# Gated cross-attention and FP4 feed-forward on one core: seven pairs of gate and up and all of down turned by DMA, layer norm sums by ScalarE, another order of work up to tile 6

## The diff under test

Of the 11 pairs of gate and up, pairs 4 to 10, and the four blocks of down, are no longer turned by TensorE. Once such a block is quantised, ScalarE copies its high part to fp16, GpSimd subtracts that from the fp32 values to make the low part, and the DMA queue moves both parts through its transpose into the weights. The parts lie in bytes that are free by then, so each has waits for its space. The fp16 weights get another layout: 128 columns of one 128-row block stand together for each of the four (or eleven) slices of the contracted dimension, so a matmul of 512 columns reads four runs of 128. ScalarE makes the sums of the layer norms (a sum, a small scaling, a sum of squares about the mean) that VectorE made with `bn_stats` and `bn_aggr`; GpSimd does one small operation more for each. For tiles 1 to 3 the normalised x lies in a bank of PSUM until it is rounded. The fixed lists of all engines are reordered up to tile 6.

```diff
-        wgu_hi = sb("wgu_hi", [P, KD, 2 * HID], F16)
+        wgu_hi = sb("wgu_hi", [P, 2 * KH, KD, P], F16)
-        wd_hi = wd[:, 0:KH * D].rearrange("p (k n) -> p k n", k=KH)
+        wd_hi = wd[:, 0:KH * D].rearrange("p (r k n) -> p r k n", r=KD, k=KH)
...
+        MOVED = 4
+        FIRST_MOVED = range(MOVED, MOVED + TILES)
+        LAST_MOVED = range(MOVED + TILES, NPAIR)
...
+            def move_gu(j):
+                done = gu_first if j in FIRST_MOVED else gu_last
+                for made, part, to in ((gu_high_part, moved_high(j), wgu_hi), (gu_low_part, moved_low(j), wgu_lo)):
+                    w.wait_ge(made, j - MOVED + 1)
+                    n = 2 // moves_of(j)
+                    for i in range(moves_of(j)):
+                        at = gu_at(2 * j + i)
+                        e.dma_start_transpose(to[:, at:at + n, :, :].rearrange("p n k c -> p (n k) c"),
+                                              part[:, i * n * D:(i + 1) * n * D]).then_inc(done, 16)
+            def move_down(r):
+                w.wait_ge(val_mm, CT)
+                w.wait_ge(d_high_part, r + 1)
+                e.dma_start_transpose(wd_hi[:, r, :, :], down_high_part(r)).then_inc(d_moved, 16)
+                w.wait_ge(d_low_part, r + 1)
+                e.dma_start_transpose(wd_lo[:, r, :, :], down_low_part(r)).then_inc(d_moved, 16)
...
+            def gu_low_of(j):          # GpSimd
+                w.wait_ge(gu_high_part, j - MOVED + 1)
+                w.wait_ge(gu_q, j + 1)
+                e.tensor_tensor(moved_low(j), chunk(j)[0], moved_high(j), ALU.subtract).then_inc(gu_low_part, 1)
+            def gu_high_of(j):         # ScalarE
+                w.wait_ge(gu_q, j + 1)
...
+                e.copy(moved_high(j), chunk(j)[0]).then_inc(gu_high_part, 1)
...
+            def x_stats(t):            # ScalarE; was bn_stats, bn_aggr and two small ones on VectorE
...
+                e.activation(unread[0][:, :], x_tile(t), ACT.Copy, accum_out=sum2[:, :]).then_inc(*step())
+                w.wait_ge(act_step, step.n)
+                e.activation(neg_mean2[:, :], sum2[:, :], ACT.Copy, scale=-1.0 / D).then_inc(*step())
+                w.wait_ge(act_step, step.n)
+                e.activation(unread[1][:, :], x_tile(t), ACT.Square, bias=neg_mean2[:, :], accum_out=var2[:, :]).then_inc(x_var, 1)
...
             def gate_up(t, c, m):
-                w.wait_ge(gu_lo, 1 + max(place[m, r] for r in range(c0 // P, (c0 + n) // P)))
+                last = max(place[m, r] // 2 for r in range(c0 // P, (c0 + n) // P))
+                w.wait_ge(gu_lo, 2 * min(last + 1, MOVED))
+                if last >= MOVED:
+                    w.wait_ge(gu_first, FIRST_MOVES)
+                if last in LAST_MOVED:
+                    w.wait_ge(gu_last, LAST_MOVES)
...
-                    terms += [(hi[:, k, :], wgu_hi[:, k, cols]), (hi[:, k, :], wgu_lo[:, k, cols]), (lo[:, k, :], wgu_hi[:, k, cols])]
+                    terms += [(hi[:, k, :], wgu_hi[:, rows, k, :]), (hi[:, k, :], wgu_lo[:, rows, k, :]), (lo[:, k, :], wgu_hi[:, rows, k, :])]
...
-            gu_turn(20)
-            gu_turn(21)
             gate_up(0, 0, 0)
-            gu_subtract(20)
-            gu_subtract(21)
             gate_up(0, 1, 0)
             gate_up(0, 0, 1)
             gate_up(0, 1, 1)
-            down_turn(0)
             gate_up(0, 2, 0)
```

More of the change, by code:

```diff
@@ L256, in wide_c, with gu_at, moved_low, moved_high @@
             return at.bitcast(BF16)
-        def gu_cols(n):
+        def gu_at(n):
             m, r = pairs[n // 2][n % 2]
-            return slice(m * HID + r * P, m * HID + (r + 1) * P)
+            return m * KH + r
+        MOVED = 4
+        def moved_low(j):
+            return chunk(j)[0][:, 0:D].bitcast(F16)
+        def moved_high(j):
+            return (xn1[:, j - MOVED, :] if j < MOVED + TILES else chunk(j - 1)[0][:, D:2 * D]).bitcast(F16)
+        def down_low_part(r):
+            return down_raw[:, r, 0:HID // 2].bitcast(F16)
+        def down_high_part(r):
+            return (down_raw[:, r - 1, HID // 2:HID] if r > 0 else arena[:, taken[0]:taken[0] + HID // 2]).bitcast(F16)
+        def moves_of(j):
+            return 1 if gu_at(2 * j + 1) == gu_at(2 * j) + 1 else 2
+        FIRST_MOVED = range(MOVED, MOVED + TILES)
+        LAST_MOVED = range(MOVED + TILES, NPAIR)
+        FIRST_MOVES = 16 * 2 * sum(moves_of(j) for j in FIRST_MOVED)
+        LAST_MOVES = 16 * 2 * sum(moves_of(j) for j in LAST_MOVED)
+        DOWN_MOVES = 16 * 2 * KD
         def down_c(r):
@@ L304, in build @@
         turn_bank = {name: (6, 7)[n % 2] for n, name in enumerate(turns)}
+        turn_bank |= {("xn", TILES + i): (4, 5, 4, 6)[i] for i in range(TILES)} | {("d_top", 0): 6, ("d_pow", 0): 6}
         turn_bank |= {name: (2, 3)[n % 2] for n, name in enumerate(first)}
@@ L465, in sync_program @@
             load_x(1)
+            for j in FIRST_MOVED:
+                move_gu(j)
             load_down(2)
             load_down(3)
+            for j in LAST_MOVED:
+                move_gu(j)
             def x_turn(t):
@@ L536, in sync_program @@
             move_values(3)
+            move_values(4)
             x_turn(1)
-            move_values(4)
+            x_turn(2)
+            move_down(0)
             move_values(5)
+            move_down(1)
             move_values(6)
             move_values(7)
-            x_turn(2)
+            move_down(2)
+            move_down(3)
             x_turn(3)
@@ L679, in pool_program @@
             x_stats(0)
+            gu_low_of(8)
+            gu_times(10)
+            gu_low_of(9)
+            x_stats(1)
             x_times(0)
-            gu_times(10)
+            gu_low_of(10)
+            x_stats(2)
             down_divide(0)
-            x_stats(1)
             down_divide(1)
-            x_stats(2)
+            down_divide(2)
+            x_times(1)
             ln1(1)
-            x_times(1)
             down_times(0)
-            down_divide(2)
+            down_times(1)
+            down_low_of(0)
             down_divide(3)
@@ L741, in pool_program @@
                 h_divide(t, 0)
+                if t % TILES == 0 and t // TILES + 1 < NBATCH:
+                    ln1(t // TILES + 1)
                 h_divide(t, 1)
@@ L791, in down_folds @@
                 e.activation(d_s, d_s, ACT.Copy, scale=fold_d[:, :]).then_inc(d_fold, 1)
[L793 to L804, removed]
+            def gu_high_of(j):
+                w.wait_ge(gu_q, j + 1)
+                if j == MOVED:
+                    w.wait_ge(xn_turned, TILES)
+                if j >= MOVED + TILES:
+                    w.wait_ge(gu_low_part, j - MOVED)
+                e.copy(moved_high(j), chunk(j)[0]).then_inc(gu_high_part, 1)
@@ new lines, in down_high_of, with ln1_stats @@
+            def down_high_of(r):
+                w.wait_ge(d_q, r + 1)
+                if r > 0:
+                    w.wait_ge(d_low_part, r)
+                else:
+                    w.wait_ge(gu_last, LAST_MOVES)
+                e.copy(down_high_part(r), down_raw[:, r, :]).then_inc(d_high_part, 1)
+            def ln1_stats(b):
+                w.wait_ge(x_in[b % SLOTS], 16 * (b // SLOTS + 1))
+                if b > 0:
+                    w.wait_ge(ln1_rstd, b)
+                    w.wait_ge(xn_made, TILES * b)
+                    w.wait_ge(x_var, stats_made[0])
+                for i in range(TILES):
+                    if i >= 2:
+                        w.wait_ge(act_step, step.n - 1)
+                    e.activation(unread[i % 2][:, :], x_tile(b * TILES + i), ACT.Copy, accum_out=sum1[:, i:i + 1]).then_inc(*step())
+                w.wait_ge(act_step, step.n)
+                e.activation(neg_mean1[:, :], sum1[:, :], ACT.Copy, scale=-1.0 / D).then_inc(*step())
+                w.wait_ge(act_step, step.n)
+                for i in range(TILES):
+                    if i >= 2:
+                        w.wait_ge(act_step, step.n - 1)
+                    e.activation(unread[i % 2][:, :], x_tile(b * TILES + i), ACT.Square, bias=neg_mean1[:, i:i + 1],
+                                 accum_out=var1[:, i:i + 1]).then_inc(*step() if i < TILES - 1 else (ln1_var, 1))
+                stats_made[1] = b + 1
@@ L818, in x_apply @@
                 w.wait_ge(x_rstd, t + 1)
-                if t > 0:
+                if t == 1:
+                    w.wait_ge(gu_neg, NPAIR)
+                if t > 1:
+                    w.wait_ge(x_rounded, t)
+                if t > 0 and not x_in_psum(t):
                     w.wait_ge(xq_made, t)
-                e.activation(x_v, x_tile(t), ACT.Identity, bias=shift2[:, :], scale=rstd2[:, :]).then_inc(x_norm, 1)
+                e.activation(x_w(t), x_tile(t), ACT.Identity, bias=shift2[:, :], scale=rstd2[:, :]).then_inc(x_norm, 1)
             def x_squares(t):
@@ L930, in attention_part @@
                     return
-                if b == CUT - 1 and (s, at) == (2, "d soft"):
+                if (s, at) == (0, "d stats"):
```

(175 more changed lines are left out.)

566 lines of the change are left out of this document (238 added, 328 removed).

## What the kernel has to compute

```python
# attention with keys and values from the context; x2 = x + tanh(g) * attention(layernorm(x))
kp = ctx @ Wk.T;  vp = ctx @ Wv.T + bv;  qp = layernorm(x) @ Wq.T + bq
probs = softmax(qp @ kp.T / sqrt(512))
x = x + tanh(g_xattn[0]) * ((probs @ vp) @ Wo.T + bo)

def fp4_quant_dequant(x):            # blocks of 16 along the last dim
    scale = maximum(max(abs(xb)) / 6.0, 1e-12)
    q = GRID[searchsorted(MID, abs(xb / scale))] * sign(xb) * scale   # 0 .5 1 1.5 2 3 4 6
def fp4_linear(x, w):
    return fp4_quant_dequant(x) @ fp4_quant_dequant(w).T

n = layernorm(x)
h = silu(fp4_linear(n, w_gate)) * fp4_linear(n, w_up)
out = x + tanh(g_ffn[0]) * fp4_linear(h, w_down)
```

## Where the time went without the edit

| | before |
|---|---|
| time, median of 3 | 840.69 us (840.12 to 841.32) |
| the profiled execution, time | 840.67 us |
| the profiled execution, span | 838.9 us |
| TensorE (PE) busy | 832.3 us, 99% of the span |
| VectorE (DVE) busy | 704.9 us, 84% |
| ScalarE (ACT) busy | 378.2 us, 45% |
| GpSimd (POOL) busy | 366.2 us, 44% |
| DMA engines, share of 16 engines' span | 36.3% in the main queue |

### One profiled run, no edit

The page is one execution under the profiler, slowest core; times in us unless marked ns, Lnnn a source line. Parts: engine busy times, 40 slices in busy tenths (PEclk is TensorE's granted clock), DMA queues, the critical chain, the costliest instruction groups (busy, mean ns, idle before and its releaser), DMA issues.

```text
span 838.9 us, 11587 instructions
## 1 busy us (share of the span) xinstructions
PE 832.3 (99%) x4175; PEld 424.4 (51%) x4175; DVE 704.9 (84%) x1174; ACT 378.2 (45%) x669; POOL 366.2 (44%) x284
## 2 busy tenths in 40 slices
PE   9999999999999999999999999999999999999997
PEld 5666556544554445444544444445544454444443
DVE  5897899889988899988897899789888989777753
ACT  3566575834354535434453445335533454333320
POOL 3487464444434343444433543454344534344321
PEclk9999999999999999999999999999999999999999
DMA  9723020063164234531542265224532343222322
GB/s 319 280 83 106 13 60 20 13 145 73 21 146 113 60 61 102 122 64 46 108 119 48 61 110 134 59 61 96 99 61 60 85 84 73 60 60 51 63 55 73
DMA packets 170528, 72.70 MB, mean 87 GB/s; under 512 B 154227, under 2 KB 155621, under 8 KB 170471
## 3 DMA queue, kind: packets, MB, share of 16 engines
q1 hardware_dynamic: 170471, 71.97, 36.3%
HBM read 22.76 MB, written 8.39 MB: 37 GB/s over the span
## 4 chain that ended last, share of the span: by engine, by line
PE 94%; DMA 2%; issue 1%; SPq 1%; DVE 1%; ACT 0%; POOL 0%; POOLq 0%
PE banks L1810 61%; PE banks L1934 26%; PE banks L1816 2%; DMA wd<-in_ctx_dram 1%; PE banks L1804 1%; PE banks L1908 1%; PE banks L1873 1%; PE banks L1899 1%; PE banks L1898 1%; PE banks L1829 1%; DVE arena L1280 0%; DMA arena<-h_parts 0%; PE banks L1874 0%; POOL arena L587 0%; PE banks L1835 0%
## 5 line engine op out<-in xcount | busy, mean ns | idle before, releaser
L1810 PE MATMUL banks<-wgu_hi,x_T 128*128 128x512 f16 (+1 forms) x1536 | 440.3, 361 | 0.0
L1810 PE MATMUL banks<-wgu_lo,x_T 128*128 128x512 f16 (+1 forms) x768 | 277.5, 361 | 0.0
L1934 PE MATMUL banks<-wd,arena 128*128 128x512 f16 x1056 | 233.8, 379 | 1.1 <-DMA arena<-h_parts 1.1
L1810 PEld LDWEIGHTS banks<-wgu_hi,x_T 128*128 128x128 f16 x1536 | 150.4, 98 | 153.3 <-issue 0.5
L1934 PEld LDWEIGHTS banks<-wd,arena 128*128 128x128 f16 x1056 | 102.8, 98 | 122.8 <-DVE ring L1479 1.5
L587 POOL TENSOR_TENSOR arena<-arena,h_r 128x1024 f32<-128x1024 f32 (+1 forms) x60 | 92.0, 1534 | 129.5 <-DVE h_r L1232 129.5
L587 POOL TENSOR_TENSOR arena<-arena,h_s 128x1024 f32<-128x1024 f32 x64 | 90.2, 1410 | 85.1 <-DVE arena L1280 43.4
L1810 PEld LDWEIGHTS banks<-wgu_lo,x_T 128*128 128x128 f16 x768 | 75.1, 98 | 76.5 <-issue 0.7
L587 POOL TENSOR_TENSOR xwork<-xwork,x_s 128x512 f32<-128x512 f32 x32 | 37.2, 1164 | 169.2 <-DVE xwork L1280 169.2
L1455 DVE SCALAR_TENSOR_TENSOR arena<-arena,scal,banks 128x512 f32<-128x512 f32 (+1 forms) x90 | 62.6, 696 | 46.4 <-PE banks L1810 44.6
L913 ACT ACTIVATE arena<-banks,scal 128x512 f32<-128x512 f32 (+1 forms) x96 | 62.0, 648 | 82.3 <-PE banks L1810 81.7
(11 more groups left out here) (184 smaller groups left out, 963.3 us busy)
## 6 DMA issues: line engine op xcount, KB each, us to landing
ring<-in_x_dram SPq DMA_DIRECT2D x8, 1024.0 KB, 5.1
out_dram<-ring SPq DMA_DIRECT2D x32, 256.0 KB, 2.1
arena<-in_L_ffn_w_down_dram SPq DMA_DIRECT2D x4, 704.0 KB, 4.0
arena<-in_L_ffn_w_gate_dram SPq DMA_DIRECT2D x5, 512.0 KB, 9.7
arena<-in_L_ffn_w_up_dram SPq DMA_DIRECT2D x5, 512.0 KB, 10.4
ring<-in_L_xattn_Wk_dram SPq DMA_DIRECT2D x4, 256.0 KB, 5.8
ring<-in_L_xattn_Wq_dram SPq DMA_DIRECT2D x4, 256.0 KB, 6.4
wd<-in_ctx_dram SPq DMA_DIRECT2D x1, 1024.0 KB
```

The source lines that it names most:

```text
L1810: ended = e.matmul(at, l, r, start=(i == 0), stop=(i == len(terms) - 1))
L1934: ended = e.matmul(down_ps(t)[:, :], l, r, start=(k == 0 and i == 0), stop=(k == KH - 1 and i == 2))
```

## A guess before measuring

TensorE was taken as the bound, busy 832.3 of 838.9 us. The sum was 840.7 - 16.3 (work removed) + 3 (new waits) = 827.4 us, 8 times in 10 between 823.5 and 834 us.

## Measured

Run time stayed within half a per cent, down by 0.26%.

The changed kernel takes 838.43 us (median of 7, 837.8 to 838.97), the kernel before 840.69 us (840.12 to 841.32) on the same chip: a ratio of 0.9974, with a 95% interval of 0.9965 to 0.9983. It is faster, by 2.3 us and not by the 13.3 us that were forecast. The profiled spans are 837.1 and 838.9 us.

The account below looks back on a forecast made before the run.

Parts of the forecast that it names:

- 16.3 us of TensorE work: Turns and subtractions leaving TensorE: seven gate and up pairs, 9.1 us, and four down blocks, 7.2 us, all on the chain.
- 3 us of new waits: In tiles 0 to 3, TensorE was expected to wait 3 us in all, added to the forecast time.
- The new layout: Matmuls reading four runs of 128 should cost nothing: the old subtraction read so and took 379 ns.
- What was given back: First tiles need x and last weights about 9 us earlier, first h 16 us earlier; 3 us of waits expected.
- the seven pairs: Gate and up pairs leaving TensorE: 1.30 us each in turns and subtractions, 9.1 us together.
- Both under half busy: ScalarE and GpSimd, which make the weights' parts off TensorE, were each said to be under half busy.
- over 90% busy from 40 to 240 us: VectorE's load before the change; without the layer norm sums it could follow TensorE's shorter list.
- the long chain of the last weights: Last pair's round, multiply, high copy, low part, then one-queue transposes ahead of tile 0's x: longer than before, like down's.

## Looking back

### Why the prediction was wrong

The prediction was 827.4 us, from 840.7 us less 16.3 us of TensorE work plus 3 us of new waits. The measured time is 838.4 us, 2.3 us less than before where 13.3 us were forecast.

**What was right.** TensorE bounded the kernel before (832.3 of 838.9 us busy), and the transposes and subtractions left its list as counted. The new layout cost nothing: the 512-column gate and up products take 379 ns and 314.5 us in both traces. The DMA took the weights' moves: each held its queue for some 1.3 us and landed 2.8 to 3.4 us (medians) after its issue, and TensorE waits for none of them.

**The step that failed: "I expect some waits of TensorE in tiles 0 to 3, 3 us in all".** What was given back is 14.5 us: 9.7 us ahead of the first gate product, which starts at 109.5 us and not at 108.5 - 8.7 = 99.8 us; 3.3 us from there to the first down product; 1.5 us later. The prediction put no term at all on what lies ahead of tile 0, though the diff reorders it. That is the main cause of the measured outcome: at the start the new lists make TensorE wait 4.9 us for the maximum of the weights (which VectorE has at 34.2 us, and at 34.3 us in the kernel before), and TensorE then runs at a granted clock of 0.50, 1.2 GHz, for about 5 us, which costs 2.2 us more. One key product of 2.3 us stood ready behind the turn of that maximum; the next needs ScalarE's first key copy, which now comes at 35.3 us and not at 29.1 us. So TensorE comes to the turn of the layer norm outputs 7.9 us later than before, which is nearly all that the seven pairs give (9.1 us).

Before, TensorE had no wait and no low clock here. The Trainium skill, "TensorE: Matmul & The Clock Gate", part "The HAM clock gate", says that the throttled rate is the default and that activity releases it; the trace agrees, with 1.00 before the 4.9 us of idleness, 0.50 after it, and 1.00 again from 40 us on, behind the key products.

**It was not one misplaced step, but a set of lists.** With TensorE's start alone put back the kernel took 844.7 us, against 841.1 us of the kernel before, since ScalarE has the first layer norm sums ahead of the key copies and TensorE waited 4.1 us for one of them. With only these sums back on VectorE it took 840.5 us. With both, and ScalarE's copies in the old order too, 836.9 us against 840.7: then the weights' first turn, put ahead of a product that was ready, waited 3.6 us, and the clock fell again. With that product first and one swap of two steps in tile 2 it took 833.0 us against 841.2, a gain of 8.3 us, where the change as it stands gives 2.3. So a new order of steps, with the first four tiles' sums back on VectorE, gave back 6.0 of the 14.0 us that the changed kernel lacks (16.3 less 2.3); the whole start put back gave only 1.5 us by itself, as the next early step took the rest. Every list is followed strictly in order, so each mend but the last showed the next step that stood too early in one engine's list or too late in another's. The Trainium skill, "PSUM — Partial Sum Buffer", part "Engine vs sequencer instructions", says the same: the queues of ScalarE, VectorE and GpSimd are strict FIFO and matmuls start in program order; here, with TensorE's start alone put back, a copy that is 0.4 us long held TensorE for 4.1 us.

**"Both under half busy" was the wrong reading.** It was taken from shares of the whole span. Where the weights are quantised, from 50 to 110 us, GpSimd was busy 36.5 of 60 us before; the low parts and the small layer norm step brought it to 55.8. With the lists mended as far as they were, it was busy 58.0 of 60 us, the chain of waits ran through it from 42 to 86 us, and moving one more step gave nothing (833.4 against 840.6 us; 833.0 against 841.2 us without it). With the added subtractions cut to almost nothing the time fell by 1.7 us with one order of the lists (837.8 to 836.2 us) and by 1.0 us, hardly clear of the scatter, with another (833.0 to 832.0 us); ScalarE's list still held TensorE in both. So GpSimd's added work was not what took most of the gain there; the cut was not tried on the kernel as changed. The chain names GpSimd as the next limit, but no run tests that: its work was not cut with that last step moved. The prediction's other share, VectorE "over 90% busy from 40 to 240 us", was also read too high: it was busy 179.1 of these 200 us, and 50.9 of 60 from 50 to 110 us. No term of the sum hangs on it.

**The waits in tiles 0 to 3** were forecast at 3 us and measured at 2.7 us, for h of tiles 0 and 1. The cause was not the long chain of the last weights, as was thought: GpSimd did the small layer norm steps of tile 3 (3.5 us) ahead of x of tile 2. With these two swapped on GpSimd, and the two that follow them on ScalarE, the kernel was 2.7 us faster. The 1.5 us lost after the first down product (with a wait for h at the end 0.6 us shorter than before) are about the size of two waits of TensorE, 1.5 us in all, for transposed rows of layer norm outputs; the chain of waits ahead of the one near 311 us runs back through ScalarE's sums and GpSimd's power. That these sums cause it is read from the chain alone and was not tested.

**What stays open.** 8 us of the 16.3 are still missing in the run with a gain of 8.3 us, 7.3 us of them by the first down product (at 173.3 us, where 166.0 us would be the full gain). In its trace 2.6 us are a wait for a copy of ScalarE's, and about 2 us the clock after it (sixteen matmuls took 6.2 us, where the same work took 4.3 us before). But with that copy moved early both were gone and the time did not fall, so these 4.6 us can't be put down to the copy alone. How the loss divides between GpSimd and single steps of the lists is not settled.

### What to carry to other kernels

Work taken off the bounding engine is worth its price only where the others can come earlier by as much: read their busy share in that stage, not in the span (GpSimd: 44% of the span, but 36.5 of 60 us there, and 55.8 after the change). When fixed lists are reordered, go through the new list of the bounding engine step by step and ask for each when its input is made; a step put ahead of ready work costs its wait and the low clock after it. And when mending one such wait moves it to another engine's list, mend the lists together: here the two single edits measured 3.6 us slower and 0.6 us faster than the kernel before, both worse than the change as it stands (2.3 us faster), and the set 8.3 us faster.

### What the runs showed of the hardware

- The clock fell after one wait of 2.6 us (0.67 from 55 to 58 us) and after one of 3.6 us (0.50 from 44 to 50 us), and stayed at 1.00 through the two waits of 1.7 and 1.0 us that ended at 138.8 and 149.5 us. What the fall cost was about 2 us each time, as much as a short wait.
- A layer norm sum is dearer on ScalarE: for a tile 0.62 + 0.19 us (sum and reading the accumulator), 0.20 us, and 0.72 + 0.19 us, together 1.9 us in three steps that wait for each other, where VectorE took 0.68 + 0.18 + 0.15 + 0.14 = 1.15 us. The first four tiles' sums kept ScalarE from 29.7 to 35.3 us.
- The same subtraction of 128x512 on VectorE (the low part of x) took 0.63 us at 103.2 us and 2.41 us at 135.8 us. In the second case GpSimd was in a multiplication of 2.59 us that had begun at 135.06 us, and it ended 0.55 us ahead of VectorE's. The Trainium skill, "SBUF — State Buffer", part "Who interferes with whom", says that a VectorE instruction with two SBUF inputs contends with a GpSimd instruction that reads SBUF, for a shared pair of ports, and that the second one is blocked, not slowed; the two durations agree with that, and no run here separates it.
